# Five loads and one GpSimd sum moved to later slots in a transformer layer on eight cores

**Profiler page.** How to read it: one execution, slowest core, us unless ns; L and a number is a source line. 1 busy time by engine, 2 the same in 40 slices (tenths; PEclk the granted TensorE clock), 3 DMA queues, 4 the chain that set the end, 5 groups by cost and what they waited for, 6 DMA issues and landing times.

```text
span 148.6 us, 2473 instructions; the slowest of 8 cores (144.2 to 148.6 us)
## 1 busy us (share of the span) xinstructions
PE 122.2 (82%) x851; PEld 67.0 (45%) x863; DVE 103.3 (70%) x268; ACT 74.1 (50%) x168; POOL 68.7 (46%) x85
## 2 busy tenths in 40 slices
PE   6899999669720699999999999979999989899700
PEld 2335447425300345446555556446445447476400
DVE  5547964799920257889897977998705464899792
ACT  4008970029700446675865755645885834313810
POOL 8604999997740123533131330630441550921771
PEclk9999999999995569999999999999999999999985
DMA  3941565135755240000000000000000001001002
GB/s 95 208 115 48 105 128 118 41 101 63 240 104 120 69 110 2 2 0 7 0 2 4 1 1 0 2 4 0 2 4 2 0 0 35 0 4 38 0 0 71
DMA packets 6964, 6.87 MB, mean 46 GB/s; under 512 B 840, under 2 KB 6216, under 8 KB 6952
## 3 DMA queue, kind: packets, MB, share of 16 engines
q1 hardware_dynamic: 6712, 6.32, 18.4%
q0 software_dynamic: 240, 0.39, 1.4%
HBM read 2.97 MB, written 0.52 MB: 24 GB/s over the span
## 4 chain that ended last, share of the span: by engine, by line
PE 40%; DMA 18%; DVE 18%; SPq 8%; issue 5%; ACT 5%; POOL 3%; POOLq 1%; DVEq 0%; ACTq 0%
PE PV L428 10%; PE S L381 9%; PE ST L412 8%; DMA qs<-nrows 7%; DMA ks<-k_parts 6%; SPq L294 5%; DMA consts_s<-consts 5%; PE S L383 4%; PE S L520 3%; DVE sum_v L808 2%; DVE nmax L719 2%; DVE st L746 2%; DVE x L830 2%; POOL rs L967 2%; PE XA L440 1%
## 5 line engine op out<-in xcount | busy, mean ns | idle before, releaser
L719 DVE TENSOR_REDUCE nmax<-S 128x1 f32<-128x512 f32 (+3 forms) x88 | 52.6, 635 | 21.5 <-PE S L383 21.2
L594 ACT ACTIVATE prob<-ST 128x512 f32<-128x512 f32 x80 | 45.4, 601 | 35.1 <-PE ST L412 30.0
L945 POOL TENSOR_SCALAR_AFFINE_SELECT prob<-prob 128x512 f32<-128x512 f32 x32 | 20.3, 636 | 44.8 <-ACT prob L594 44.7
L412 PE MATMUL ST<-qs,ks 128*128 128x128 bf16 (+3 forms) x121 | 28.3, 302 | 8.5 <-DMA qs<-nrows 7.5
L381 PE MATMUL S<-ks,qs 128*128 128x384 bf16 (+3 forms) x108 | 29.6, 309 | 2.0 <-DVE nmax L719 1.4
L383 PE MATMUL S<-masks_s 128*128 128x128 bf16 x128 | 25.9, 225 | 1.8 <-DMA ks<-k_parts 1.4
L428 PE MATMUL PV<-prob,vx 128*32 128x512 f32 (+3 forms) x256 | 24.2, 451 | 0.9 <-POOL prob L945 0.5
L381 PEld LDWEIGHTS S<-ks,qs 128*128 128x128 bf16 x112 | 11.2, 101 | 18.0 <-DVE nmax L719 13.7
L412 PEld LDWEIGHTS ST<-qs,ks 128*128 128x128 bf16 x128 | 10.4, 99 | 18.5 <-DMA qs<-nrows 7.8
L383 PEld LDWEIGHTS S<-masks_s 128*128 128x128 bf16 x128 | 13.0, 101 | 4.6 <-issue 1.8
L379 PE MATMUL S<-k_raw,prob 128*128 128x512 f32 (+3 forms) x32 | 10.6, 457 | 0.0
(11 more groups left out here) (140 smaller groups left out, 175.6 us busy)
## 6 DMA issues: line engine op xcount, KB each, us to landing
ks<-k_parts SPq DMA_DIRECT2D x12, 128.0 KB
qs<-q_parts SPq DMA_DIRECT2D x9, 128.0 KB
xT_s<-xT SPq DMA_DIRECT2D x2, 256.0 KB, 6.4
rotation_s<-rotation SPq DMA_DIRECT2D x1, 512.0 KB, 6.8
x_s<-x SPq DMA_DIRECT2D x2, 256.0 KB, 3.4
we_s<-we SPq DMA_DIRECT2D x1, 512.0 KB, 7.8
out<-x SPq DMA_DIRECT2D x4, 128.0 KB, 1.8
qs<-q_parts POOLq DMA_DIRECT2D x3, 128.0 KB, 6.7
```

The lines of the kernel that those rows point to most:

```text
L412: mm = nc.tensor.matmul(ST[t % 2][:, at:at + n], ks[row][:, h, P * kb:P * (kb + 1)], qs[row][:, h, P * kb:T], start=True, stop=True)
L594: nc.scalar.activation(prob[:, TU * (v % 2) + t, :], ST[t % 2][:], ACT.Exp, scale=SCALE).then_inc(exp_done, 1)
L719: V_.tensor_reduce(nmax[i % 2][:, heads[0]:heads[-1] + 1, qt], S[k % 3][:, 0:n * len(heads)].rearrange("p (h n) -> p h n", n=n), AX.X, ALU ...
L945: G_.affine_select(out=block_, in_=block_, compare_op=ALU.is_ge, fill=0.0, base=0, pattern=pattern, channel_multiplier=-1).then_inc(masked, 1)
```

**Timings so far.**

| what | before |
|---|---|
| time, median of 3 runs | 150.79 us (150.59 to 153.26) |
| the profiled execution: time | 150.3 us |
| its span, slowest core (core 4) | 148.6 us |
| spans of the 8 cores | 144.2 to 148.6 us |
| TensorE busy | 122.2 us (82%) |
| VectorE busy | 103.3 us (70%) |
| ScalarE, POOL busy | 74.1 us, 68.7 us |
| granted TensorE clock, mean of core 4 | 0.948 |
| granted clock, slices at 44.6 to 55.7 us | 0.5, 0.5, 0.6 |
| chain of waits: DMA `qs<-nrows` | 7% |
| chain of waits: DMA `ks<-k_parts`, issue of stacks | 6%, 5% |

**Computes.**

```python
q, k, v = (split_heads(x @ W.T + b) for W, b in ((Wq, bq), (Wk, bk), (Wv, bv)))
q, k = rope(q), rope(k)
att = softmax(where(tril, einsum('bhqd,bhkd->bhqk', q, k) / sqrt(8), -inf))
y = einsum('bhqk,bhkd->bhqd', att, v)
x = layernorm(x + merge_heads(y) @ Wo.T + bo)
gates = softmax(x @ Wg); top_g, top_i = top_k(gates, 2)     # weights normed to 1
y_e = x @ We[e] + be[e]                                     # e = 0..7
x = layernorm(x + sum_over_top2(top_g * y_e))
```

**Patch.** The five loads (x in two parts, output bias, expert weights, their bias; 1,344 KB in all) are issued at slot 38, no longer at 13, after SyncE has waited for row 1's stacks instead of row 0's. POOL's sum of x and output bias goes from slots 26 and 37 to slots 52 and 63.

```diff
                 if n == LOADS_AT:
 
-                    sp.wait_ge(stacked["k"][0], 16 * 6)
-                    sp.wait_ge(stacked["q"][0], 16 * 3)
-                    sp.wait_ge(q_stacked_pool, 16 * 3)
+                    sp.wait_ge(stacked["k"][1], 16 * 6)
+                    sp.wait_ge(stacked["q"][1], 16 * 6)
                     for r in range(ROWS):
                         sp.dma_start(x_s[r][:], x[T * r:T * (r + 1), :].rearrange("(c p) d -> p c d", p=P)
                                      ).then_inc(x_loaded, 16)
@@
-LOADS_AT = 13
+LOADS_AT = 38
@@
-XB_AT = 26
+XB_AT = 52
```

**Estimate beforehand.** It took the kernel to be bound, where the change acts, by one small transfer, unit 1's row maxima. 7.2 + 3.2 = 10.4 us at most, less 1 and 0.6 us, gave net 8.8 us: 142.0 us, range 139.0 to 146.5 us.

**After the run.** The kernel now needs 5.0% less time.

| what | before | after |
|---|---|---|
| time, median of 4 runs | 151.14 us (150.59 to 153.26) | 144.1 us (142.7 to 158.65) |
| span of the profiled execution, slowest core | 148.6 us (core 4) | 142.6 us (core 6) |
| spans of its cores | 144.2 to 148.6 us | 138.1 to 142.6 us |
| TensorE busy | 82% | 87% |
| chain of waits: DMA `qs<-nrows` | 7% | 3% |

The ratio of after to before is 0.950, with a 95% interval of 0.936 to 0.965: the kernel is faster by 5%.

What follows compares the result with a forecast made beforehand.

Steps and rivals of the forecast that it cites:

- The landing time: Slot 29: unit 1's row maxima, ready at about 38.0 us, land at 41 to 42.5 us, leaving 0 to 0.6 of 7.47 us wait.
- What the stall cost afterwards: Slots 29 to 36 after the wait: slowed matmuls take 8.86 us instead of 5.6 us, another 3.2 us to gain.
- What comes back: Slots 38 to 51: unit 3's maxima, issued behind the moved loads, cost up to 2.2 us; 1 us charged.
- a pace limited elsewhere: No place in the kernel named: 0.6 us charged against the gain for a pace that stays limited elsewhere.
- The rival: Before slot 29: stacks' many short packets hold the maxima, landing near 49 us; time stays 150.3 us; chance of within 2%: 0.10.

**Why the prediction was right, and which of its terms were off.**

**The cause.** The kernel got 5% faster (151.14 to 144.1 us in the medians, ratio 0.950) because 1,344 KB of loads no longer move ahead of an 8 KB transfer that TensorE waits for. The transfer carries the row maxima of the second of eight units of attention, and its first use is slot 29 of the kernel's list. On core 4 the flight of that transfer fell from 9.94 to 4.37 us and TensorE's wait from 7.47 to 0.66 us; over the eight cores the wait fell from 6.6 to 0.8 us on average. That the loads do it, and not the move of POOL's sum, is shown by the kernel with the sum's move alone: ratio 0.996 (0.986 to 1.005), which leaves the sum 1.4% at most; and with the sum left in place and 768 KB of the loads moved, the mean wait fell to 1.5 us. With the loads put right behind the second unit's transfer, the wait came back at the third unit's, 1.6 to 2.6 us on the four cores read: it goes where the loads go.

**The forecast as a whole.** It said 142.0 us in a range of 139.0 to 146.5, and faster. That held. The gain was 7.0 us by medians, or 7.4 us by the median of the three faster executions of after (143.77 us), where 8.8 us were forecast from 150.8 us. The mechanism was right, the sizes of its terms were not, and part of their errors cancelled.

**The landing time.** The forecast let the maxima of the second unit, ready at about 38.0 us, land at 41 to 42.5 us and kept at most 0.6 us of the wait. On core 4 they landed at 43.0 us, and the eight cores kept 0.54 to 1.14 us. The reason is in the chain of waits: SyncE issues q's last part, which POOL finishes at 37.93 us, ahead of the maxima, so these go out at 38.59 us, and the flight behind the stacks (the copies of q in parts of 128 KB) still takes 4.4 us. Together that is 5.0 us, where 3 to 4.5 us were allowed.

**What the stall cost afterwards.** The forecast added 3.2 us for the seven slots behind the wait, 29 to 36, from 8.86 us against 5.6 us at the mean pace of a unit. (TensorE's timeline has 8.69 us; the 8.86 us take the end of the stretch from another view, the chain of waits.) The mechanism was right: after the stall the granted clock was 0.50 (the 1.2 GHz level) and the matmul took 0.61 us; without it, 1.00 and 0.39 us. The size was off: at full clock these seven slots take 6.2 us on every core, not 5.6, and the mean return was 1.9 us (2.5 us on core 4). The pace of a unit's eleven slots is not that of the seven that were priced.

**What comes back.** The forecast charged 1 us for the fourth unit's maxima, which are issued behind the moved loads. No core waited for them: the loads, alone in the queue, landed within 7.6 to 8.2 us (cores 6 and 4), and on core 4 the pace of 8.87 us a unit did not change. A further 0.6 us was charged for a pace limited elsewhere, with no row behind it; none was. That the metric did gain less than the sum has another reason, the next point.

**The term that was missing.** On core 4 the gain was 8.9 us, close to the 8.8 us forecast, and that is in part luck: 6.8 us less wait and 2.5 us less in slots 29 to 36, less 0.4 us of later arrival, against a forecast of 7.2 and 3.2 less 1.6. The metric is the slowest of eight cores, and that gained 6.0 us in the profiles. Of the difference of 2.9 us, 2.1 lie in the choice of the core: core 4, the slowest of before, was one of those whose maxima landed late (49.4 us, the mean 48.5), and the mean of the eight gained 6.8 us. The other 0.8 us is that the slowest core of after stands further above the mean (2.2 us) than that of before (1.4 us). It is another core, late already at slot 29.

In the profile after, cores 3 and 6 lost 2 us to a collision of VectorE with POOL at about 28 us and then had a granted clock of 0.51 to 0.64 over windows of 4 us from 30 to 38 us; they reached slot 29 at 44.4 and 44.9 us and ended at 141.8 and 142.6 us, when the quickest core took 138.1 us. The collision falls before the loads are issued in either kernel. Core 5 came late without that collision (43.6 us; clock 0.65 in 34 to 38 us). Two further executions of after have such spreads too: the slowest cores took 142.0 us (clock 0.947) and 141.0 us (0.969), while the quickest took 137.0 and 137.9 us; they have no trace, so their cause is not shown. Whether the long wait of before would have hidden such a delay is not shown either, since no core of that profile had the collision. The forecast read one core, and neither the other seven nor what differs among them had a term in it.

**The rival.** It said that the copies of q and k of the batch row 1 (the stacks) hold the maxima, so that nothing would be gained. With the loads gone the maxima flew for 4.4 us behind the stacks on core 4, not for 9.9; the wait fell to 0.8 us, and the rival is out.

**Bytes or the queue's order?** With the maxima on ScalarE's own queue the loads still delayed them: 6.9 us on core 4 from issue to use, now at the first unit, 6.9 to 9.8 us over the four cores read, and the kernel took 148.45 us, where the kernel before took 148.79 and 149.28 us on the same chip. The Trainium skill, "DMA: Bandwidth & Descriptors", section "Issuing engines are not separate DMA queues", says that DMAs of all issuing engines run on the same 16 DMA engines and interleave, and that several issuers only save sequencer time. The 6.9 us agree with the first half. With the loads on ScalarE's queue instead, the mean wait was 2.5 us, not 6.6, and the DMA engines were busy 0.67 to 0.81 of 30 to 34 us, not 0.33 to 0.58; how much of that is more than saved issue time stays open. The engines were not full while TensorE stood: on core 4 before they were busy 0.57 and 0.52 of the two stretches of 4 us from 42 to 50 us. What held the small transfer in them is thus known only as the loads and stacks ahead of it, not as a limit that was reached.

**Not proportional.** With 576 KB (x and output bias) left in the old place and 768 KB moved, the mean wait was 1.5 us, where proportion gave 2.5 to 4.5. It took 144.43 us, 3% below the kernel before on the same chip, in one execution. On core 4 the DMA engines of the changed kernel are busy 0.18 of 30 to 34 us and 0.32 of 34 to 38 us, so a first half megabyte has room there. That this room is the reason was argued from the windows, not tested by itself.

**What to carry to other kernels.**

Look up, for each small transfer on the critical path, how many bytes are in flight when it is issued, on every queue; put bulk loads that are needed late behind it, and behind the next ones as well, since here a place between two of them only handed the wait on. A queue of its own did not protect the small transfer from bulk here (6.9 to 9.8 us), while a queue of its own for the bulk took away part of the wait (6.6 to 2.5 us), not all. When a long wait goes, ask on all cores what it was worth and which core becomes the slowest: here single cores gained 3.1 to 10.4 us, the mean 6.8 us and the metric 6.0 us, and the core that was read, the slowest of before, 8.9 us.

**What the runs showed of the hardware.**

From issue to use, an 8 KB transfer took 4.0 to 4.5 us over the eight cores behind 128 KB stack copies, 6.9 to 9.8 us beside 1,344 KB of loads on another queue, and 5.1 to 10.9 us behind both in one queue.

VectorE's cast of 128x16 elements took 0.18 us where POOL did not run beside it, and 0.49 us on core 1 and 1.24 us on core 3 of the same execution where it did; the subtraction after it took 0.17 and 1.18 us. Each of the long ones began while an instruction of POOL on SBUF tiles ran, and each long cast ended within 0.04 us of it; the long subtraction ended 1.29 us into a POOL row of two instructions that is 2.48 us long. The Trainium skill, "SBUF — State Buffer", section "Who interferes with whom", says that VectorE in a two-port mode (casts can enter it), or with two SBUF inputs against a GpSimd instruction that reads SBUF, shares one port pair with GpSimd, and whoever comes second is blocked for the whole instruction. The timelines agree with it.
